# The last projection's second half is added ahead of y's fold; idle products around the last gated transposes change

**Profiler page.** The page is one execution under the profiler, slowest core; times in us unless marked ns, Lnnn a source line. Parts: engine busy times, 40 slices in busy tenths (PEclk is TensorE's granted clock), DMA queues, the critical chain, the costliest instruction groups (busy, mean ns, idle before and its releaser), DMA issues. The chain is left out here.

```text
span 304.4 us, 5414 instructions
## 1 busy us (share of the span) xinstructions
PE 283.1 (93%) x1872; PEld 242.2 (80%) x1872; DVE 258.8 (85%) x328; ACT 223.0 (73%) x640; POOL 154.5 (51%) x184
## 2 busy tenths in 40 slices
PE   3996899999998999999999999999999999899693
PEld 2753768879897897899888988898888988698463
DVE  0298499969999999995998999995989999996756
ACT  2348989687887689697778689797877897957224
POOL 2391609891934982937246754665493714422100
PEclk9999799999999999999999999999999999999869
DMA  7998400197474736564668635856757265538002
GB/s 226 330 363 250 180 0 11 57 253 185 95 187 82 192 70 165 106 173 104 161 151 198 148 106 131 203 107 149 173 139 203 38 152 124 109 71 167 7 0 69
DMA packets 18955, 42.89 MB, mean 141 GB/s; under 512 B 3305, under 2 KB 9969, under 8 KB 18929
## 3 DMA queue, kind: packets, MB, share of 16 engines
q0 software_dynamic: 5264, 15.73, 28.3%
q1 hardware_dynamic: 13664, 26.82, 27.2%
HBM read 25.64 MB, written 1.18 MB: 88 GB/s over the span
## 5 line engine op out<-in xcount | busy, mean ns | idle before, releaser
L1442 POOL TENSOR_SCALAR e_sb<-e_sb,rsum 128x128 f32<-128x128 f32 x120 | 102.8, 1123 | 16.9 <-DVE rsum L1054 16.9
L1082 DVE TENSOR_TENSOR_SCAN wqkv_f<-decay,wqkv_f 128x1024 f32<-128x1024 f32 x32 | 75.6, 2362 | 1.4 <-ACT decay L802 0.4
L1431 POOL DMA_DIRECT2D y_sb<-wqkv_f x27 | 23.5, 869 | 75.4 <-DMA y_sb<-wqkv_f 41.3
L486 PE MATMUL proj_ps<-wp_f,o_sb 128*128 128x256 f32 x240 | 57.0, 380 | 0.0
L802 ACT ACTIVATE decay<-dt,a_mat 128x255 f32<-128x255 f32 x128 | 54.0, 498 | 0.8 <-DVE dt L1243 0.8
L486 PEld LDWEIGHTS proj_ps<-wp_f,o_sb 128*128 128x128 f32 x240 | 43.3, 190 | 5.5 <-issue 0.8
L1050 DVE TENSOR_REDUCE negmax<-s_ps 128x2 f32<-128x512 f32 (+1 forms) x48 | 31.4, 681 | 15.0 <-PE s_ps L438 13.9
L371 PE MATMUL w_ps<-xT_hi,wqkv_hi 128*128 128x256 f16 x150 | 41.0, 273 | 1.6 <-ACT q_sb L750 1.6
L1074 DVE TENSOR_TENSOR wqkv_f<-du,b_row 128x1024 f32<-128x1024 f32 x32 | 42.3, 1322 | 0.0
L373 PE MATMUL w_ps<-xT_hi,wqkv_lo 128*128 128x256 f16 x150 | 40.9, 273 | 0.0
L372 PE MATMUL w_ps<-xT_lo,wqkv_hi 128*128 128x256 f16 x150 | 40.9, 273 | 0.0
(11 more groups left out here) (219 smaller groups left out, 542.3 us busy)
## 6 DMA issues: line engine op xcount, KB each, us to landing
y_sb<-wqkv_f POOLq DMA_DIRECT2D x27, 512.0 KB, 5.1
b_row<-bc_rows SPq DMA_DIRECT2D x16, 512.0 KB, 4.5
c_row<-bc_rows SPq DMA_DIRECT2D x16, 512.0 KB, 4.4
wp_f<-in_wpT SPq DMA_DIRECT2D x1, 2048.0 KB, 12.8
wqkv_f<-in_wqkvT SPq DMA_DIRECT2D x1, 1536.0 KB, 7.5
resid<-in_x SPq DMA_DIRECT2D x1, 1024.0 KB, 5.1
y_sb<-u POOLq DMA_DIRECT2D x4, 256.0 KB, 4.1
wqkv_f<-in_wqkvT SPq DMA_DIRECT2D x1, 768.0 KB, 8.1
```

The costliest lines, as they stand in the source:

```text
L486: m = pe.matmul(proj_ps[:, a * HID:(a + 1) * HID], o_sb[:, h, a * P:(a + 1) * P], wp_f[:, g * QPG + h, :], start=g == h == a == 0, stop=g ...
L1082: dve.tensor_tensor_scan(h_st[:, t % RING, :], decay[:, t % RING, :], drive[:, t % 2, :], 0.0, ALU.mult, ALU.add).then_inc(scan_done, 1)
L1442: pool.tensor_scalar(e, e, rsum[:, i % 2, 2 * h + n:2 * h + n + 1], 1.0, ALU.mult, ALU.mult).then_inc(e_scaled, 1)
```

**Starting point.**

| | us |
|---|---|
| median of 3 runs | 302.99 |
| lowest, highest | 302.7, 304.75 |
| profiled execution, its own time | 306.21 |
| profiled execution, span of the trace | 304.4 |

**Task.**

```python
def _L0_attn_ref(x, weight_qkv, weight_proj):      # 16 heads of 128, 4 KV heads, causal softmax
    ...
    return jnp.einsum('bse,he->bsh', out, weight_proj)
...
def _L0_xattn_ref(hidden_states, z, ...):          # hidden_states = ctx, z = the normalised x
    ...                                            # in_proj, causal conv, silu, dt/B/C, scan over 256 steps
    def step(state, inp):
        d, b, c, u = inp
        dA = jnp.exp(d[..., None] * A)
        state = state * dA + (d * u)[..., None] * b[:, None, :]
        y = jnp.einsum('bdn,bn->bd', state, c)
        return (state, y)
    ...
    y = y + D[None, :, None] * x
    y = y * silu(z)
    return jnp.swapaxes(y, 1, 2)
...
def _L0_ffn_ref(x, W_up, W_down, W_gate, W_expert):
    logits = jnp.einsum('bsd,ed->bse', x, W_gate)
    routing_weights, selected_experts = jax.lax.top_k(logits, TOP_K)
    shared_out = jnp.einsum('bsd,od->bso', jax.nn.relu(jnp.einsum('bsd,od->bso', x, W_up)), W_down)
    rw = jax.nn.softmax(routing_weights, axis=-1)
    expert_out = jnp.einsum('bsd,do->bso', x, W_expert)
    moe_out = jnp.sum(rw, axis=-1, keepdims=True) * expert_out
    return shared_out + moe_out
...
x = _layernorm(x + _L0_attn_ref(x, ...), axis=-1)
x = _layernorm(x + _L0_xattn_ref(ctx_1024, x, ...), axis=-1)
x = _layernorm(x + _L0_ffn_ref(x, ...), axis=-1)
```

**Change tried.** On VectorE `fold_last`, which adds the halves of y, now stands behind `add_last(1)` instead of ahead of `routing_weights(LB - 1)`. On TensorE three idle products are put ahead of the wait for the second half's gate, eight instead of four follow the gated transposes, and two as before follow the transposes of x2.

```diff
--- before.py
+++ after.py
@@ -72,7 +72,7 @@
 ACT_TAIL = {"x1": (0, "b"), "sigmoid": (1, "0"), "x2": (2, "0"), "x2T": (2, "a"), "relu": (3, "a"), "weights": (3, "a"),
             "out": (7, "0")}
 
-WARM = (4, 2)
+WARM = (3, 8, 2)
 UNITS = ("gT", "x2T", "logits", "up", "down", "expert")
 
 BEHIND = ((LB - 1, "x2T"), (LB - 1, "logits"), (LB - 1, "top"))
@@ -690,19 +690,21 @@
             expert_out(LB - 1)
             pe.wait_ge(proj_added, B)
             for j in range(2):
+                if j:
+                    idle_products(WARM[0])
                 pe.wait_ge(last_gated, j + 1)
                 for a in range(2):
                     m = pe.transpose(last_ps["gT"][a][:, j * P:(j + 1) * P],
                                      gated[:, j * HID + a * P:j * HID + (a + 1) * P], ident[:])
                     if j:
                         m.then_inc(last_full[f"gT{a}"], 1)
-            idle_products(WARM[0])
+            idle_products(WARM[1])
             for a in range(2):
                 pe.wait_ge(x2_ready, 2 * LB + a + 1)
                 for kk in range(KT):
                     m = pe.transpose(last_ps["x2T"][a][:, kk * P:(kk + 1) * P], res2[:, a, kk * P:(kk + 1) * P], ident[:])
                 m.then_inc(last_full[f"x2T{a}"], 1)
-            idle_products(WARM[1])
+            idle_products(WARM[2])
             for a in range(2):
                 pe.wait_ge(last_x2T[a], 1)
                 if a == 0:
@@ -1343,9 +1345,9 @@
             add_groups()
             sum_last_tile()
             add_last(0)
-            fold_last()
             routing_weights(LB - 1)
             add_last(1)
+            fold_last()
             gate_last(0)
             mix_shared(LB - 1)
             gate_last(1)
```

**Estimate beforehand.** It took the last 25 us as a serial chain with no tile left to hide behind. 1.75 + 0.15 + 0.3 + 0.4 + 0.6 = 3.2 us off 302.99 gave 299.8 us, between 298.7 and 301.8.

**Effect.** Faster: a run takes 0.67% less time than it did.

The change gave 302.89 us (median of 22 runs, 301.82 to 304.28). The kernel before, timed again beside it, gave 305.69 us (median of 22 runs, 302.7 to 308.67), not the 302.99 of its first three runs. The ratio is 0.9933 with a 95% interval of 0.9910 to 0.9957: faster by 0.7%, or 2.0 us of 305.69. The medians differ by 2.8 us; the ratio comes out smaller because it leaves out the runs more than 1.5% above the fastest of their kernel, which are the five longest of the kernel before (307.31 us and more) and none of the change.

The account below looks back on a forecast made before the run.

Parts of the forecast that it names:

- Earlier gate: In the tail on VectorE: add, moments and centring move into the idle stretch before y's fold; second gate 1.75 us earlier.
- The clock holds: TensorE behind the gate stays at 2.4 GHz: gated transposes save 0.15 us, next ones 0.3, two products 0.4, up products 0.6.
- the first up products: TensorE's first up products, 1.43 us at half clock, were to save about 0.6 us at full clock.
- The reason given for the clock: TensorE idle from 285 to 286 us, clock 0.50 from 289; immediate gated transposes plus three and eight products should hold 2.4 GHz.
- 302.99 becomes 299.8: Whole kernel: the summed saving of 3.2 us taken from a time before of 302.99 us gives 299.8 us.

**Why the gain was real but the predicted time was not.**

The tail is counted here from the start of VectorE's add of the earlier head groups (`add_groups`), an event that the change leaves alone; the stretch from the second gate to the last normalisation is its later part.

**The main cause** of the measured gain is that the second half's add no longer waits behind y's fold (`fold_last`). The add, its moments and centring fill time in which VectorE had waited for y's last accumulating transfer; the second gate, VectorE's product of y and silu for the second half, came 1.86 us earlier in one pair of traces (one of the kernel before, one of the change) and 1.36 in the other (10.84 and 10.35 against 8.98 and 8.99 us behind `add_groups`). The second cause, of much the same size, is TensorE's clock: it stayed at 1.00 instead of falling to 0.50, which took 1.12 and 1.79 us off the stretch from the gate to the last normalisation. Together the tail lost 3.04 and 3.14 us. The moved fold by itself, with the idle products as before, had both in its trace: the gate at 9.88 us and 13.41 us behind it, although y landed late; it took 303.92 us, against 305.61 for the kernel before. The added idle products by themselves had only the clock: the gate at 10.57 us and 13.42 us behind it, and 304.07 us. The times do not rank the two (ratios 0.9945 and 0.9931, with intervals that overlap); the ranking rests on the traces.

**Earlier gate, forecast 1.75 us: right.** 1.86 and 1.36 us; what it saves depends on when y lands. In the old order the gate comes 4.94 us behind the fold's start (10.84 - 5.90 and 10.35 - 5.41), in the new one 2.52 (8.98 - 6.46), with the fold starting at 6.46 or when y lands, whichever is later. With the fold moved and nothing else changed y landed later and the fold started at 7.34; by this the gate would stand at 12.28 in the old order and at 9.86 in the new one, where 9.88 was measured.

**The clock holds, forecast 1.45 us in four terms: it held, and the sum lies between the two measured (1.12 and 1.79).** In the first pair the gated transposes saved 0.15 (forecast 0.15), the transposes of the normalised rows x2 0.25 (0.3), the two idle products behind them 0.42 (0.4), and the first up products 0.30, where 0.6 was forecast: they took 1.13 us at full clock where the forecast had about 0.8. The whole sum of 3.2 us is off the tail's 3.04 by less than this one term, as the gate's term was 0.11 too small.

**The reason given for the clock was only half right.** The prediction tied it to the idle microsecond ahead of the first gated transposes, and to the added products. With the added products and the old order, the fold first, that pause stayed (1.26 us) and the clock held. With the new order, the fold behind the second add, and the six idle products of the kernel before (four behind the gated transposes, two behind those of x2) it held too. With the new order and no idle products at all it fell, and the kernel took 305.49 us. So some of the six old products are needed, and the seven added ones changed nothing in the one trace that can be compared (13.41 us from the gate to the last normalisation with and without). Whether they help in other executions is open: the ratios with the moved fold alone (0.9945) and with the whole change (0.9933 and 0.9916) overlap within their intervals.

One number covers the executions without a trace: the mean granted clock over the whole execution. Its median was 0.983 and 0.980 for the kernel before on two chips (31 and 19 executions) and 0.980 for the new order without idle products. It was 0.989 for the change (22 executions), 0.989 for the moved fold alone, 0.990 for the added products alone, and 0.989 for the old order with three products between the gated transposes and four behind. So the kernels that held the clock in their traces mostly did so in the other executions too, as far as a mean over the whole execution can say, and three products between the transposes seem to be enough in the old order. Which length of pause is too long is not shown: pauses of 1.04 and 0.97 us lost the clock, and pauses of 1.14 and 0.43 or 1.26 and 0.32 us did not.

**Where the time went wrong: "302.99 becomes 299.8".** The sum was 3.2 us and the tail lost 3.04, but it was taken from a level that the kernel before does not have on average. The trace it rested on was of an execution that took 306.21 us, while the 302.99 was the median of three runs; 22 runs gave 305.69, and 31 and 19 further runs on two other occasions 305.61 and 306.16. That 302.99 was so low looks like chance: two of the three first runs are among the three shortest of the 22. From 305.7 the same sum leads to 302.5, and 302.89 was measured; the range ended at 301.8. The step that failed is the base, and with it the width of the range: 3.2 us between the profiled execution and the median stood in the table of times before and were left unused.

**Why the times show 2.0 to 2.8 us and not 3.0.** The medians differ by 2.8 us, the ratio says 2.0. The part ahead of the tail varies from execution to execution in all these kernels alike: `add_groups` began between 273.6 and 277.2 us in eight traces. Part of that is TensorE's clock near the start. Windows of the change, and then of the added products in the old order, the one execution with the early tail:

```profile
30.00:32.00 2.00, 0.62 (x3) 0.56 (x4) 0.20 (x1) 2.00 (x8) 0.43 (x2) 0.74 1.00 363
32.00:34.00 2.00, 2.00 (x10) 1.93 (x10) 0.29 (x1) 1.97 (x4) 2.00 (x6) 0.50 0.78 320
```

```profile
30.00:32.00 2.00, 2.00 (x14) 1.80 (x15) 0.73 (x2) 2.00 (x4) 1.86 (x5) 1.00 1.00 406
32.00:34.00 2.00, 2.00 (x16) 1.74 (x15) 1.48 (x3) 1.97 (x7) 2.00 (x5) 1.00 0.23 92
```

At 1.00 throughout, the first scan began at 43.8 us instead of 45.7 to 46.7 in the seven other traces. Not all of that lead comes from this stretch. From TensorE's first product behind its pause there (L435) to the first scan it took 13.8 us at full clock, 14.4 to 14.5 in the four traces with a short stretch at half clock and 15.6 to 15.8 in the three with a longer one. The change's profiled execution is one of the four; the other 1.4 us of its 2.0 were lost before, mostly in the first products of the execution: the second eight (L400) took 2.87 us against 1.89. The profiled executions of the change had a front part 0.3 to 0.9 us longer than those of the kernel before. Whether the change makes the front part slower at all cannot be said from so few traces.

**What to carry to other kernels.**

When an engine waits for a slow transfer, put ahead of that wait whatever is ready and not dependent on it; the gain is not only the wait that the work fills, but that later landings of the transfer are hidden too, here up to 6.46 us behind `add_groups`, where the fold can first start. A pause of TensorE near a serial tail is worth counting twice, once as time and once for the clock of what follows: taking out the six idle products behind the gated transposes and those of x2 cost 4.0 us in a trace and 1.4 to 2.0 us by the ratios, while adding seven to them brought nothing that the trace shows. And before a difference is subtracted from a median, compare the profiled execution's own time with that median; if they differ by as much as the gain, the range has to hold both levels.

**What the runs showed of the hardware.**

- Executions of almost the same code differ in whether TensorE's clock drops. In all eight traces TensorE waited 3.54 or 3.55 us for ScalarE ahead of its product at 30 to 32 us (L435). The clock fell to 0.50 (1.2 GHz) in seven of them, between 28.8 and 32 us, and stayed at 1.00 in the eighth, in which the way from that product to the first scan was 0.6 to 2.0 us shorter. The Trainium skill, "TensorE: Matmul & The Clock Gate" (Part 1: The HAM clock gate), says that the throttled state is the default, that activity releases it, and that the outcome is run-variable. The traces agree on the last, with two levels, 1.00 and 0.50. A throttled start fits the first eight products, which took 3.75 us in six traces where eight of the same form took 1.89 later, though the granted clock reads 1.00 in both rows.
- The clock can fall behind a pause as well as in it. In the second trace of the kernel before it was 1.00 through two microseconds in which TensorE was nearly idle (284.6 to 286.6) and fell at about 288. In its first trace it fell near 287.3, in the second of the two pauses. With y late it fell near 286.9, in a pause of 3.40 us, and without idle products near 289.2, in one of 2.48 us. It was back 3 to 10 us later, so most of the cost lies in the work behind.
- A 512-column fp16 product takes 0.43 us at half clock (0.85 for two) and 0.22 at full (0.43 for two). The Trainium skill, "TensorE: Matmul & The Clock Gate" (Part 1: The HAM clock gate), gives 426.7 and 215.7 ns from start to start; the trace agrees.
- GpSimd's eight scalings ahead of y's last transfers took 4.47 to 4.50 us in six traces and 6.54 and 6.56 us in two, with the same GpSimd code. In the two, VectorE's scan of 2.51 us began 3.4 us behind the first scaling, not 4.17, and the last scaling took 2.82 us and ended 0.65 us behind the scan; y landed 7.34 and 7.86 us behind `add_groups` there, and 5.41 to 5.90 in the three other traces in which the fold waited for it. That the scan holds up the scaling is read from the times and was not tried by a run.
